# Routing the first mixture of experts in pieces: group 0 in the last attention slots, groups 1 to 3 inside the first mixture

### Which function is being tuned?

```python
X = X + ctx @ wo
h2 = rmsnorm(X, norm2_w).reshape(B * S, d)
logits = h2 @ router_w
probs = jax.nn.softmax(logits, axis=-1)
topw, topi = jax.lax.top_k(probs, TOP_K)
topw = jax.nn.softmax(topw, axis=-1)
combine = jnp.sum(jax.nn.one_hot(topi, N_EXPERTS, dtype=h2.dtype) * topw[..., None], axis=1)
shared = swiglu(h2, sh_gate, sh_up, sh_down)
gate = jnp.einsum('td,edf->etf', h2, e_gate)
up = jnp.einsum('td,edf->etf', h2, e_up)
eout = jnp.einsum('etf,efd->etd', jax.nn.silu(gate) * up, e_down)
spec = jnp.einsum('etd,te->td', eout, combine)
```

### Which lines change?

Group 0 is routed inside the slots of the self attention: its scales on VectorE in slots 4 to 8, the scaled tokens in slot 9, and turns, logits, the two largest and the combine weights in the last slots. The scales of groups 1 to 3 are computed on GpSimd. Their scaled tokens, turns, logits and weights are inserts of the first group's mixture. The exponentials of the router are made from a hyperbolic tangent, as (1 + t) / (1 - t) with t the hyperbolic tangent of half the argument, the quotient on VectorE. The second mixture's weights are turned through one bank of PSUM (7) where there were two. Some tiles are laid out in another order. The core of the diff:

```diff
-    TB, RB, LB = (5, 7), ((0, 7), (5, 5)), (1, 5)
+    TB, RB = 7, ((4, 5, 5, 5), (5, 5, 5, 5))
...
+            def token_scales(lo, n):
+
...
+                step(pool.tensor_tensor(a_, a_, c_, ALU.add))
+                inverse_root(rstd[:, at], a_, b_)
+                pool.sem_inc(r_sem[0]["scale"], 1)
+
             def low_tokens(m, g):
 
                 pool.wait_ge(r_sem[m]["ht"], g * 2 + 3)
                 at = bass.ds(g * GT, GT)
                 pool.tensor_tensor(H2L[:, at], HT[m][side(m, g)][:], H2H[:, at].bitcast(F32), ALU.subtract).then_inc(r_sem[m]["low"], 1)
 
-            for g in range(G):
-                low_tokens(0, g)
+            token_scales(GB, 2 * GB)
+            low_tokens(0, 0)
+            token_scales(3 * GB, GB)
...
-            mixtures(pool, chunks, {}, matching)
+            mixtures(pool, chunks, by_chunk((2, lambda: low_tokens(0, 1)), (5, lambda: low_tokens(0, 2)), (8, lambda: low_tokens(0, 3))), matching)
...
+            def tangents(p):
+                act.wait_ge(r_sem[0]["e1"], 2 * p + 2)
+                act.activation(PR[:, routed(p), :], PR[:, routed(p), :], ACT.Tanh, scale=0.5).then_inc(r_sem[0]["e1"], 1)
+
+            def tangent_of_two(p):
+                act.wait_ge(r_sem[0]["e2"], 2 * p + 2)
+                act.activation(wsel[:, routed(p), 1], wsel[:, routed(p), 1], ACT.Tanh, scale=0.5).then_inc(r_sem[0]["e2"], 1)
+
+            def turned_weights(k, bank, lo, n):
+                act.wait_ge(r_sem[0]["ct"], k + 2)
+                act.activation(CWT[:, lo * P:(lo + n) * P], PS[:, bank, 0:n * P // 2].bitcast(BF16), ACT.Copy).then_inc(r_sem[0]["ct_sb"], 1)
...
+                if of(1) == B - 1:
+                    tangents(0)
+                if of(0) == B - 1:
+                    tangent_of_two(0)
...
+                if of(3) == B - 1:
+                    turned_tokens(0, 0)
...
-            mixtures(act, chunks, by_chunk(*((c, turn(t)) for t, c in enumerate(TURN_AT))), matching)
+            mixtures(act, chunks, by_chunk(*((c, turn(t)) for t, c in enumerate(TURN_AT)), (0, lambda: turned_weights(0, 4, 0, GB)),
+                                           (1, lambda: turned_tokens(0, 1)), (4, lambda: turned_tokens(0, 2)), (7, lambda: turned_tokens(0, 3)),
+                                           (10, lambda: tangents(1)), (12, lambda: tangent_of_two(1)),
+                                           (15, lambda: turned_weights(1, 5, GB, 2 * GB)), (16, lambda: turned_weights(2, 5, 3 * GB, GB))), matching)
...
+            R0 = r_sem[0]
+            ROOT = rstd[:, 0:GB]
+
...
+            def scaled_tokens(g):
+                if g >= 1:
+                    dve.wait_ge(R0["scale"], 3 if g == G - 1 else 2)
+                if g >= 2:
+                    dve.wait_ge(R0["t"], g)
+                for j in range(GB):
+                    b = g * GB + j
+                    ins = dve.tensor_scalar(HG[0][g % 2][:, j, :], Z[:, b, :], rstd[:, b:b + 1], None, ALU.mult)
+                ins.then_inc(R0["h"], 1)
+
+            C0 = Chain(r_chain[0], 18)
+
+            def logits_of_group(g):
+                at = slice(g * GB, (g + 1) * GB)
+                dve.wait_ge(R0["lg"], g + 2)
+                dve.tensor_copy(LG[:, at, 0:E0], PS[:, RB[0][g], 0:GB * E0].rearrange("p (b e) -> p b e", b=GB)).then_inc(R0["lg_sb"], 1)
+                dve.wait_ge(R0["lg_sb"], g + 2)
+                for b in range(g * GB, (g + 1) * GB):
+                    ins = dve.max(top[:, b, :], LG[:, b, 0:E0])
+                ins.then_inc(R0["top"], 1)
+
+            def less_largest(p):
+                at = routed(p)
+                dve.wait_ge(R0["top"], 2 if p == 0 else G + 1)
+                dve.tensor_tensor(PR[:, at, 0:E0], LG[:, at, 0:E0], top[:, at, 0:1].broadcast_to([P, at.stop - at.start, E0]), ALU.subtract)
+                dve.tensor_tensor(PR[:, at, E0], top[:, at, 1], top[:, at, 0], ALU.subtract).then_inc(R0["e1"], 1)
+
+            def places(p):
+                at = routed(p)
+                nb = at.stop - at.start
+                C0.begin(p)
+                for b in range(at.start, at.stop):
+                    ins = dve.max_index(topi[:, b, :], top[:, b, :], LG[:, b, 0:E0])
+                C0(ins)
+                C0(dve.tensor_copy(topf[:, at, :], topi[:, at, 0:2]))
+                dve.wait_ge(consts, 3)
+                io = iota_e[:, 0:E0].unsqueeze(1).broadcast_to([P, nb, E0])
+                for k, to in ((0, comb), (1, combt)):
+                    C0(dve.tensor_tensor(to[:, at, 0:E0], io, topf[:, at, k:k + 1].broadcast_to([P, nb, E0]), ALU.is_equal))
+
+            def difference_of_two(p):
+
+                at = routed(p)
+                e, t = PR[:, at, :], t_b[:, at]
+                dve.wait_ge(R0["e1"], 2 * p + 3)
+                C0(dve.tensor_scalar(e, e, -1.0, 1.0, ALU.mult, ALU.add))
+                C0(dve.reciprocal(e, e))
+                C0(dve.tensor_reduce(t, PR[:, at, 0:E0], AX.X, ALU.add))
+                C0(dve.tensor_scalar(t, t, -0.5 * E0, None, ALU.add))
+                C0(dve.reciprocal(t, t))
+                dve.scalar_tensor_tensor(out=wsel[:, at, 1], in0=PR[:, at, E0], scalar=-1.0, in1=t, op0=ALU.add, op1=ALU.mult).then_inc(R0["e2"], 1)
+
+            def weights_in_place(p):
+                at = routed(p)
+                nb = at.stop - at.start
+                w0, w1, cm, ct = wsel[:, at, 0], wsel[:, at, 1], comb[:, at, 0:E0], combt[:, at, 0:E0]
+                dve.wait_ge(R0["e2"], 2 * p + 3)
+                C0(dve.tensor_scalar(w0, w1, -0.5, 0.5, ALU.mult, ALU.add))
+                C0(dve.tensor_scalar(w1, w1, 0.5, 0.5, ALU.mult, ALU.add))
+                C0(dve.tensor_tensor(cm, cm, wsel[:, at, 0:1].broadcast_to([P, nb, E0]), ALU.mult))
+                C0(dve.tensor_tensor(ct, ct, wsel[:, at, 1:2].broadcast_to([P, nb, E0]), ALU.mult))
+                C0(dve.tensor_tensor(cm, cm, ct, ALU.add))
+
+            def weights_in_pieces(p):
+                at = routed(p)
+                cm = comb[:, at, 0:E0]
+                high, middle, low = (CS[:, at, k * PIECE:k * PIECE + E0] for k in range(3))
+                C0(dve.tensor_copy(high, cm))
+                C0(dve.tensor_tensor(cm, cm, high, ALU.subtract))
+                C0(dve.tensor_copy(middle, cm))
+                C0(dve.tensor_tensor(cm, cm, middle, ALU.subtract))
+                dve.tensor_copy(low, cm).then_inc(R0["cs"], 1)
+                C0.end()
+
             def slot(of):
                 if of(3) is not None:
                     row_maximum(of(3), 0)
...
+                    weights_in_place(0)
+                    weights_in_pieces(0)
                 if of(1) is not None:
                     attended_tokens(of(1))
                 if of(3) is not None:
                     maximum_in_pieces(of(3))
                 if of(6) is not None:
                     queries_and_keys(of(6))
+                if of(0) == 4:
+                    mean_squares()
+                if of(0) == 5:
+                    first_root()
+                if of(0) in (6, 7, 8):
+                    better_root()
+                if of(0) == 9:
+                    scaled_tokens(0)
+                if of(3) == B - 1:
+                    logits_of_group(0)
+                    less_largest(0)
+                    places(0)
+                if of(2) == B - 1:
+                    difference_of_two(0)
...
-            dve.wait_ge(b_sem["zs"], B)
-            moments()
-            lnc(dve.tensor_tensor(t_c[:], mean[:], mean[:], ALU.mult))
-            lnc(dve.tensor_tensor(t_c[:], t_c[:], var[:], ALU.add))
-            rsqrt(r2[:], t_c[:], RMS_EPS)
...
             mixtures(dve, chunks, by_chunk(*((c, turn(t)) for t, c in enumerate(TURN_AT[:9])),
-                                           *((8 + g, lambda g=g: ffn_input(g)) for g in range(G))), matching)
+                                           (0, lambda: scaled_tokens(1)), (1, lambda: scaled_tokens(2)), (4, lambda: scaled_tokens(3)),
+                                           (3, lambda: logits_of_group(1)), (6, lambda: logits_of_group(2)), (9, lambda: logits_of_group(3)),
+                                           (9, lambda: less_largest(1)), (10, lambda: places(1)), (11, lambda: difference_of_two(1)),
+                                           (13, lambda: weights_in_place(1)), (14, lambda: weights_in_pieces(1)),
+                                           *((c, lambda g=g: ffn_input(g)) for g, c in enumerate((8, 15, 16, 17)))), matching)
...
+            def logits(m, g):
+                R, EW, w = r_sem[m], (E0, E1 + 1)[m], (wr0, wr1)[m]
+                pe.wait_ge(R["ht"], g * 2 + 3)
+                for j in range(GB):
+                    ins = pe.matmul(PS[:, RB[m][g if m == 0 else 0], j * EW:(j + 1) * EW], HT[m][side(m, g)][:, j * P:(j + 1) * P], w[:],
+                                    start=True, stop=True)
+                ins.then_inc(R["lg"], 1)
+
+            def turn_tokens(m, g):
```

(126 more changed lines are left out.)

20 lines of the change are left out of this document (8 added, 12 removed).

### What did one profiled run look like?

One profiled execution on the slowest core, in us unless ns is written; L12 is line 12 of the kernel. 1 busy time (PEld: TensorE's weight loads), 2 busy tenths in 40 slices (PEclk: granted clock), 3 DMA queues, 4 the chain that ended last, 5 costly groups with the idle time before them and its releaser, 6 DMA issues.

```text
span 551.0 us, 10850 instructions
## 1 busy us (share of the span) xinstructions
PE 477.9 (87%) x3702; PEld 360.9 (66%) x3702; DVE 383.5 (70%) x983; ACT 268.9 (49%) x502; POOL 288.8 (52%) x437
## 2 busy tenths in 40 slices
PE   3877879999998447999989998999799989898896
PEld 2765647676776346777767776768576766686674
DVE  5254458888886644785865678777877787678763
ACT  2131247777776125555436533644464447433452
POOL 6945698898850121555543545344444454343453
PEclk9995669999999656999979998999999999898999
DMA  7500000401010000200000000000000000000000
GB/s 164 176 4 0 2 1 3 107 4 51 3 51 3 2 0 0 49 0 2 1 1 0 2 0 2 1 0 0 0 0 1 1 1 1 21 0 20 1 19 20
DMA packets 19336, 9.80 MB, mean 18 GB/s; under 512 B 6519, under 2 KB 18776, under 8 KB 19288
## 3 DMA queue, kind: packets, MB, share of 16 engines
q1 hardware_dynamic: 17848, 8.84, 5.9%
q10 hardware_dynamic: 1440, 0.33, 0.3%
HBM read 8.12 MB, written 1.05 MB: 17 GB/s over the span
## 4 chain that ended last, share of the span: by engine, by line
PE 63%; DVE 19%; issue 7%; POOL 4%; ACT 4%; DMA 1%; ACTq 0%; DVEq 0%; POOLq 0%
PE PS L1608 10%; PE PS L1610 9%; PE PS L1609 9%; PE PS L1481 4%; DVE work L1164 3%; PE PS L1470 3%; PE PS L1475 3%; PE PS L1443 2%; PE PS L1515 2%; PE PS L1656 2%; PE PS L1458 2%; PE PS L1572 2%; DVE t_b L855 1%; DVE work L1169 1%; DMA w_nat<-in_L_xattn_Wq_dram 1%
## 5 line engine op out<-in xcount | busy, mean ns | idle before, releaser
L556 POOL TENSOR_TENSOR HLO<-work,HHI 128x512 fp32r<-128x512 f32 x112 | 145.5, 1299 | 183.4 <-ACT HHI L744 181.9
L751 ACT ACTIVATE work<-PS 128x512 f32<-128x512 f32 x112 | 66.8, 596 | 99.6 <-PE PS L1610 95.5
L1164 DVE TENSOR_TENSOR work<-work,PS 128x512 f32<-128x512 f32 x104 | 71.0, 683 | 56.9 <-PE PS L1656 37.3
L744 ACT ACTIVATE HHI<-work 128x512 fp32r<-128x512 f32 x111 | 69.5, 626 | 47.8 <-DVE work L1169 47.7
L1169 DVE TENSOR_TENSOR work<-PS,work 128x512 f32<-128x512 f32 x112 | 77.1, 691 | 11.4 <-ACT work L751 3.1
L960 DVE TENSOR_REDUCE nmax<-PS 128x4 f32<-128x512 f32 x64 | 42.4, 683 | 9.3 <-PE PS L1443 9.1
L1656 PE MATMUL PS<-CWT,sel 128*128 128x512 bf16 (+1 forms) x68 | 27.3, 402 | 18.7 <-DVE work L1164 18.7
L646 ACT ACTIVATE EX<-PS 128x512 f32<-128x512 f32 x64 | 35.2, 606 | 13.4 <-PE PS L1458 13.4
L1608 PE MATMUL PS<-HHI,W0H_down 128*128 128x512 f32 x72 | 35.7, 495 | 0.0
L1608 PE MATMUL PS<-H2H,W0H_gate 128*128 128x512 f32 (+1 forms) x72 | 32.7, 454 | 2.2 <-issue 1.5
L1608 PE MATMUL PS<-H2H,W0H_up 128*128 128x512 f32 (+1 forms) x72 | 30.1, 419 | 2.9 <-DVE work L1169 2.9
(11 more groups left out here) (322 smaller groups left out, 1211.0 us busy)
## 6 DMA issues: line engine op xcount, KB each, us to landing
X<-in_x_dram SPq DMA_DIRECT2D x4, 256.0 KB, 6.7
raw<-in_L_ffn_e_gate_dram SPq DMA_DIRECT2D x1, 1024.0 KB, 5.4
raw<-in_L_ffn_e_up_dram SPq DMA_DIRECT2D x1, 1024.0 KB, 7.7
out_dram<-X SPq DMA_DIRECT2D x4, 256.0 KB, 2.3
ctx_nat<-in_ctx_dram SPq DMA_DIRECT2D x2, 308.0 KB
raw<-in_L_ffn_We_gate_dram SPq DMA_DIRECT2D x1, 512.0 KB, 3.9
raw<-in_L_ffn_We_up_dram SPq DMA_DIRECT2D x1, 512.0 KB, 3.9
raw<-in_L_ffn_We_down_dram SPq DMA_DIRECT2D x1, 512.0 KB, 4.1
```

Source lines behind the costliest of these rows:

```text
L556: pool.tensor_tensor(HLO[t][:], HH[k % 2][:], HHI[t][:].bitcast(F32), ALU.subtract).then_inc(m_sem["lo"], 1)
L744: act.activation(HHI[turn_of(m, g, k)][:], HH[k % 2][:], ACT.Copy).then_inc(S["hi"], 1)
L751: act.activation(SG[c % 2][:], PS[:, c % 2, :], ACT.Silu).then_inc(S["silu"], 1)
L1164: dve.tensor_tensor(SG[c % 2][:], SG[c % 2][:], PS[:, 4, :], ALU.mult).then_inc(S["scaled"], 1)
```

### What were the times without the change?

| what | value |
|---|---|
| median of 3 runs | 547.34 us |
| the profiled execution's own time | 552.77 us |
| its span | 551.0 us |
| TensorE matmul busy | 477.9 us, 87% of the span |
| VectorE busy | 383.5 us, 70% |
| ScalarE busy | 268.9 us, 49% |
| GpSimd busy | 288.8 us, 52% |
| mean granted TensorE clock | 0.924 |
| chain that ended last, by engine | PE 63%, DVE 19%, issue 7% |

### What happened to the run time?

The kernel now needs 2.4% less time.

The changed kernel takes 534.13 us (median of 4 runs, 533.94 to 534.66) against 547.38 us for the kernel before (547.19 to 548.38). The ratio is 0.9756, with a 95% interval of 0.9741 to 0.977: 13.25 us faster.

A forecast was written before the change was run, and what follows sets the result against it. The prediction took a serial chain of VectorE and TensorE turns, with TensorE nearly idle at half clock, as the bound where the change acts. Sum: 547.3 - 28.8 + 5.0 - 1.7 + 9.5 = 531.3 us; range 525 to 538.

The forecast's parts named there:

- VectorE's term: First mixture: 3 us of TensorE waits for VectorE, which takes on the routing of groups 1 to 3.
- the attention's: Attention tail: 2 us for attention slots lengthened by group 0's routing steps.
- the start's: Start of the mixture: 3 us, as group 0's combine weights must be turned and copied before the first expert is scaled.
- the clock's: TensorE: 1.5 us for a granted clock that may still fall in the attention's thin tail.
- The gap: Between last attended tokens (182.70 us) and first mixture matmul (211.50): nearly all goes, 28.8 us taken off.
- TensorE's own routing work: First mixture: token turns, logits and weight turns of groups 1 to 3 come back, 10.1 us, about 5.0 at full clock.
- 1.7 us back: Start of the mixture: the first mixture matmuls run at full clock, saving about 1.7 us.
- the added work: VectorE, routing in the first mixture: 9.0 us for sixteen batches, about 10 for twelve with scaled tokens and tangent steps.
- bunching: VectorE, first mixture: slack over eighteen chunks about matches the new steps, but they crowd chunks 9 to 14; 3 us charged.
- The tangent's added steps: VectorE, first mixture: counted within the about 10 us for twelve batches, with no size of their own.
- the forecast's way to a slower kernel: VectorE, GpSimd's scales and single turning bank stall eighteen chunks about 1.5 us each; attention tail adds 5: about 554 us.

### Why the prediction came out as it did

The forecast was 531 us, 525 to 538; measured were 534.13. The range held, and the mechanism that carries the gain is the one forecast. That the sum came within 3 us is partly luck: VectorE's term was over 4 us too small and the attention's 2.2 us, the start's 1 us too large, the clock's 1.5 us did not appear, and the rest of the kernel came out 1.2 us shorter for no cause that is known.

The main cause of the 13.25 us is that the first mixture no longer waits for the routing of all groups. The stretch between the attention's last projection and the first mixture matmul fell from 29.3 to 0.3 us. When the routing of groups 1 to 3 was put back between attention and mixture, with everything else of the change kept, that stretch was 28.2 us again (some 5.5 us of it, by an estimate, because their turns and logits share one bank), the mixture was 12.5 us shorter, and the kernel took 551.16 us, slower than the kernel before with 546.52 us beside it.

The gap: the forecast took 28.8 us off; 29.1 went. Right.

TensorE's own routing work and the start: the forecast had 5.0 us of turns and logits at full clock, 1.7 us back for the matmuls at half clock, and 3 us of waits at the start, 6.3 us net. With VectorE's combine weights for groups 1 to 3 left out, the first mixture was 56.8 us against 50.4 before the change, and 0.9 us of it was a first chunk at half clock, so 5.5 us more. The changed kernel's trace bears the terms out one by one: its turns and logits in the mixture take about 5.5 us in all (1.0 of them for eight weight turns at half clock), and TensorE idles 1.9 us at the start (0.17, 0.76 and 0.95). With the 1.7 us that is 5.7. So only the waits at the start were over-sized.

VectorE's part: here the forecast was off. It sized the added work at about 10 us, the idle time that could take it at about as much, and the waits from it at 3. All three are larger. The routing of groups 1 to 3 kept VectorE busy for 15.3 us; the mixture before had 15.4 us of VectorE's time free (50.40 less 34.99); and leaving out the combine weights for groups 1 to 3 took 7.3 us off the mixture (6.4 as measured, 0.9 for the clock at its start), more than twice the term. That is 5.7 us of TensorE's waits between 216 and 231 us and what TensorE lost at the half clock that followed the longest of them.

The reason given for the waits was bunching, work that stands in chunks 9 to 14 of a mixture in which VectorE was already 8.91 of 10 us busy in places. The runs bear it out in part. With the same instructions spread over more chunks, the mixture was 4.8 us shorter (3.8 as measured, 1.0 for the clock). But 3.4 us of the 15.3 come of something that the forecast did not have: four small instructions took 0.6 to 1.1 us longer than beside an idle GpSimd. Spreading the work freed three of them, 2.8 us, so how much of the 4.8 us is bunching and how much is these collisions stays open. Fewer batches also made the small steps hardly cheaper: the product for `combt` took 0.29 us for sixteen batches, 0.26 for twelve (beside an idle GpSimd) and 0.19 for four. The tangent's added steps are a small part: with exponentials in its place the mixture was 1.2 us shorter.

The single turning bank, one part of the forecast's way to a slower kernel, costs nothing by itself. In the kernel before with that one thing changed the first mixture took 50.1 us against 50.4. The waits for it in the changed kernel (1.6 and 0.8 us) went with VectorE's backlog.

The attention's tail: forecast 2 us longer, measured 4.2 (94.8 to 99.0). 1.8 us of it is an order of ScalarE's that the forecast did not look at. The tangent of group 0's four weights stood ahead of two exponentials of batch 15 and waited 2.15 us for VectorE's quotient; moved behind them, it shortened the attention to 97.2 us (the kernel took 531.05 us, which by time alone is not clear of the changed kernel's). The other 2.4 us was not taken apart by a run. The trace has 1.1 us of it up to batch 12, where group 0's scales and scaled tokens are computed, and 1.3 us at batches 13 and 14, where its logits and places are.

The clock: 1.5 us were charged for a clock that falls in the thin tail. In the changed kernel's profile it stayed at 1.00 from the first attended tokens to 230 us, so the term was nil there. It fell to half at the longest wait for VectorE, which ended at 230.9 us; that is part of the 7.3 us above. In the profiles of two other variants the tail did fall to half clock (from 177 and 179 us on), and there the attention was about 1 us longer and the mixture's first chunk 0.9 to 1.0 us: the risk was real, and it cost about what was charged for it or a little more.

### What carries over to other kernels?

When serial work is hidden under a stage bound by one engine, add up the stage's second engine chunk by chunk, not over the stage: here 15 us of added VectorE work met 15 us of idle time, and it still cost 7.3 us, with ten of them in five chunks. Getting a first group through early pays as the key that lets the next stage start; with the other groups still routed ahead of that stage, it gained nothing here. In an in-order queue, put a small step that waits for another engine behind the large steps that are ready.

### What did the runs show of the hardware?

Some of VectorE's small instructions took several times as long inside the mixture as beside an idle GpSimd. VectorE in the changed kernel (start, length, instruction):

```profile
215.03 0.78 DVE L1101 CAST topf<-topi 128x24 f32<-128x24 uint32 x1
...
219.15 0.77 DVE L1115 TENSOR_SCALAR t_b<-t_b 128x12 f32<-128x12 f32 x1
...
225.00 1.37 DVE L1127 TENSOR_TENSOR combt<-combt,wsel 128x96 f32<-128x96 f32 x1
...
228.88 1.33 DVE L1136 CAST CS<-comb 128x96 bf16<-128x96 f32 x1
```

GpSimd in the same stretch:

```profile
214.47 1.30 POOL L579 TENSOR_TENSOR HLO<-work,HHI 128x512 fp32r<-128x512 f32 x1 [1.03 <-ACT HHI L775]
218.58 1.30 POOL L579 TENSOR_TENSOR HLO<-work,HHI 128x512 fp32r<-128x512 f32 x1 [2.81 <-ACT HHI L775]
...
224.96 1.30 POOL L579 TENSOR_TENSOR HLO<-work,HHI 128x512 fp32r<-128x512 f32 x1 [1.21 <-ACT HHI L775]
228.85 1.30 POOL L579 TENSOR_TENSOR HLO<-work,HHI 128x512 fp32r<-128x512 f32 x1 [2.59 <-ACT HHI L775]
```

The same four instructions in the kernel that routes groups 1 to 3 ahead of the mixture, where GpSimd had nothing to do from 202.0 us until the mixture:

```profile
205.26 0.18 DVE L1107 CAST topf<-topi 128x24 f32<-128x24 uint32 x1
...
207.46 0.17 DVE L1121 TENSOR_SCALAR t_b<-t_b 128x12 f32<-128x12 f32 x1
...
209.10 0.26 DVE L1133 TENSOR_TENSOR combt<-combt,wsel 128x96 f32<-128x96 f32 x1
...
210.22 0.21 DVE L1142 CAST CS<-comb 128x96 bf16<-128x96 f32 x1
```

Each long one started while GpSimd's subtraction ran and ended 0.04 to 0.11 us after it. Together they took 3.4 us more (4.25 against 0.82). VectorE's instructions of the mixture that read one operand from PSUM were not lengthened: the one at 222.93 us took 0.69 us, its usual length, beside GpSimd's instruction of 222.45 to 223.75. The Trainium skill, page "SBUF — State Buffer", section "Who interferes with whom", says that GpSimd shares a pair of ports with VectorE, that VectorE needs it for copies, casts and scalar operations in the modes that use two ports and for operations with two inputs in SBUF, and that who comes second blocks until the other's instruction is over. The traces agree, in kind of instruction and in length. No run took the collisions away and kept all else, so what the 3.4 us is worth in the kernel's time stays open.

A switch of ScalarE's function table took 1.28 us with no further pause. In the kernel with the router's exponentials as exponentials, from the start of the first load at 216.18 us to the first activation after the second at 219.08 us is 2.90 us, for two loads and one activation of 0.29 us. The Trainium skill, page "ScalarE: Activation LUTs", section "What ACT_TABLE_LOAD costs", gives 1283 ns for a load, as measured here, and another 1380 ns of draining for each switch, an estimate of 5.6 us for this stretch with its two switches; the measurement decides, and the drain does not show here.
